# Slots of two block mixtures numbered by partition first within a group of blocks

**Profiler page.** The page is one execution under the profiler, slowest core; times in us unless marked ns, Lnnn a source line. Parts: engine busy times, 40 slices in busy tenths (PEclk is TensorE's granted clock), DMA queues, the critical chain, the costliest instruction groups (busy, mean ns, idle before and its releaser), DMA issues. The chain is left out here.

```text
span 2552.4 us, 36849 instructions
## 1 busy us (share of the span) xinstructions
PE 1642.8 (64%) x10742; PEld 1159.2 (45%) x10742; DVE 933.4 (37%) x2543; ACT 698.9 (27%) x1759; POOL 651.9 (26%) x822
## 2 busy tenths in 40 slices
PE   3699981847974569963762750388600079896694
PEld 2455541323643459963341720388600034563683
DVE  1166655553534412228766520133211111362100
ACT  0255550135531024420220010033200044552041
POOL 0000000010102322237000577422277700120414
PEclk8699995968555579985775575699955589756596
DMA  1450000500002047741000111599711110000183
GB/s 38 122 150 1 1 9 20 172 1 5 2 3 61 14 142 227 226 133 40 1 1 0 33 46 45 154 342 343 257 45 44 45 26 0 1 2 0 46 262 93
DMA packets 214431, 201.23 MB, mean 79 GB/s; under 512 B 24835, under 2 KB 187365, under 8 KB 214232
## 3 DMA queue, kind: packets, MB, share of 16 engines
q1 hardware_dynamic: 156146, 123.66, 16.4%
q0 software_dynamic: 26368, 60.47, 7.6%
q10 hardware_dynamic: 31808, 15.73, 2.1%
HBM read 150.58 MB, written 50.10 MB: 79 GB/s over the span
## 5 line engine op out<-in xcount | busy, mean ns | idle before, releaser
L2321 POOL DMA_INDIRECT slots_in<-moe_xtok,moe_slot x168 | 175.8, 1046 | 221.7 <-DVEq L2397 169.8
L2648 POOL DMA_INDIRECT gather_got<-slots_out,moe_slot x168 | 181.9, 1083 | 84.7 <-issue 50.6
L2601 DVE COPY experts_xT<-experts_x_ps 128x512 f32<-128x512 f32 (+1 forms) x68 | 42.8, 629 | 344.4 <-PE experts_x_ps L2490 344.4
L2507 PE MATMUL experts_up_ps<-experts_xT,experts_w 128*128 128x128 f32 x1088 | 143.5, 287 | 32.4 <-DMA experts_w<-in_L_ffn_W 22.3
L2507 PEld LDWEIGHTS experts_up_ps<-experts_xT,experts_w 128*128 128x128 f32 x1088 | 133.1, 200 | 40.9 <-issue 18.9
L281 ACT ACT_TABLE_LOAD x11 | 14.1, 1283 | 472.5 <-PEq L80 472.5
L2661 PE MATMUL gather_back<-ident,gather_mix 120*128 120x120 f32 x24 | 6.4, 420 | 207.9 <-DVEq L2694 207.9
L2490 PE MATMUL experts_x_ps<-ident,experts_rows 128*128 128x128 f32 x240 | 38.6, 279 | 138.5 <-DMA experts_rows<-slots_in 138.5
L1729 PE MATMUL expert_y_ps<-expert_w,expert_hid 128*90 128x128 f32 x1024 | 122.8, 273 | 0.0
L2445 POOL DMA_DIRECT2D experts_w<-in_L_ffn_W x120 | 64.8, 540 | 213.6 <-issue 212.3
L1761 ACT ACTIVATE expert_hid<-expert_hid_ps,moe_b1T 128x180 f32<-128x180 f32 x256 | 84.3, 412 | 120.8 <-PE expert_hid_ps L1717 120.8
(11 more groups left out here) (478 smaller groups left out, 3777.5 us busy)
## 6 DMA issues: line engine op xcount, KB each, us to landing
expert_w<-in_L_ffn_w SPq DMA_DIRECT2D x128, 256.0 KB, 3.5
experts_w<-in_L_ffn_W SPq DMA_DIRECT2D x104, 192.0 KB, 4.7
experts_w<-in_L_ffn_W POOLq DMA_DIRECT2D x104, 192.0 KB, 5.2
slots_in<-zeros SPq DMA_DIRECT2D x1, 13312.0 KB, 49.1
experts_rows<-slots_in SPq DMA_DIRECT2D x52, 256.0 KB, 5.7
slots_out<-experts_y ACTq DMA_DIRECT2D x52, 256.0 KB, 5.0
sink_gates<-gate_rows SPq DMA_DIRECT2D x6, 1920.0 KB, 8.2
experts_w<-in_L_ffn_W POOLq DMA_DIRECT2D x16, 514.0 KB, 4.8
```

The lines of the kernel that those rows point to most:

```text
L2321: pool.indirect_dma_start(out=slots_in, out_offset=bass.IndirectOffsetOnAxis(ap=s.slot[:, j, t:t + 1], axis=0), in_=s.xtok[:, j, :], in_of ...
L2507: mm = pe.matmul(out, w[r][:, b, f * P:(f + 1) * P], xT[p][:, b * P:(b + 1) * P], start=True, stop=True)
L2601: dve.tensor_copy(xT[r % 2][:], x_ps[:, 0:G * P]).then_inc(xT_ready, 1)
L2648: pool.indirect_dma_start(out=got[i % 2][:, q, t, :], out_offset=None, in_=slots_out, in_offset=bass.IndirectOffsetOnAxis(ap=s.slot[:, QT ...
```

**Old kernel.**

- median of three runs: 2551.9 us
- the profiled execution, its own time: 2553.89 us
- its span in the profile: 2552.4 us
- busy over the span: TensorE, VectorE, ScalarE, GpSimd: 1642.8, 933.4, 698.9, 651.9 us
- first and last transposes of rows, both mixtures (experts_x_ps): 1630.7 and 2498.4 us
- stores of results from 1650 to 1830 us (layer 2): 47 of 256 KB
- a load of rows in layer 2, 256 KB, median from issue to landing: 5.7 us
- a store of results in layer 2, 256 KB, median from issue to landing: 5.0 us

**Reference program.**

```
# layer 2: 64 experts, the best 6 for each token (the shared experts are left out here)
top_w, top_i = jax.lax.top_k(jax.nn.softmax(x @ Wr), 6)
gate = zeros(N, 64).at[arange(N)[:, None], top_i].set(top_w / top_w.sum(-1, keepdims=True))
for e in range(64):
    routed += (silu(x @ Wg[e]) * (x @ Wu[e]) @ Wd[e]) * gate[:, e:e+1]
# layer 3: 8 experts, the best 1
for e in range(8):
    oe = relu(xf @ W1[e] + b1[e]) @ W2[e] + b2[e]
    out += where(idx == e, gate_k * oe, 0.0)
```

**Patch.** The slot number of a pair is changed within its group of blocks. Before, slot `b * 128 + p` of a group was row p of block b. Now it is `p * group + b`, so that the rows of one partition p for all of the group's blocks lie side by side in DRAM. `dispatch` rearranges the bits of the number with five integer operations on VectorE, and the load of rows and the store of results are written for the new order, with one run of `group * 512` bytes for each partition. The scatter and the gather go by the same numbers as before.

```diff
     oh = c.sb("oh", [TT, QT, TOP, E])
     slot = c.sb("slot", [TT, QT, TOP])
+    slot_i, row, blk = (c.sb(n, [TT, QT, TOP], I32) for n in ("slot_i", "row", "blk"))
...
             dve.tensor_reduce(slot[:], oh[:], AX_X, ALU.add)
             dve.drain()
-            dve.tensor_copy(s.slot[:, ts(i, QT), :], slot[:])
+            dve.tensor_copy(slot_i[:], slot[:])
+            dve.drain()
+            dve.tensor_scalar(row[:], slot_i[:], P - 1, s.group.bit_length() - 1, ALU.bitwise_and, ALU.logical_shift_left)
+            dve.tensor_scalar(blk[:], slot_i[:], P.bit_length() - 1, s.group - 1, ALU.logical_shift_right, ALU.bitwise_and)
+            dve.tensor_scalar(slot_i[:], slot_i[:], ~(s.group * P - 1), None, ALU.bitwise_and)
+            dve.drain()
+            dve.tensor_tensor(row[:], row[:], blk[:], ALU.bitwise_or)
+            dve.drain()
+            dve.tensor_tensor(s.slot[:, ts(i, QT), :], slot_i[:], row[:], ALU.bitwise_or)
             dve.drain().then_inc(slots_ready, 1)
...
-            sp.dma_start(rows[r][:], slots_in[ts(n, G * P), :].rearrange("(b p) d -> p b d", p=P)).then_inc(rows_in[r], 16)
+            sp.dma_start(rows[r][:], slots_in[ts(n, G * P), :].rearrange("(p b) d -> p b d", p=P)).then_inc(rows_in[r], 16)
...
-            act.dma_start(slots_out[ts(n, G * P), :].rearrange("(b p) d -> p b d", p=P), y[p][:]).then_inc(stored[p], 16)
+            act.dma_start(slots_out[ts(n, G * P), :].rearrange("(p b) d -> p b d", p=P), y[p][:]).then_inc(stored[p], 16)
```

**After the run.** Run time stayed within half a per cent, up by 0.32%.

The changed kernel took 2557.28 us (median of nine runs, 2554.64 to 2560.4) against 2549.73 us before (nine runs, 2545.97 to 2554.04). The ratio is 1.0032, with a 95% interval of 1.0022 to 1.0042: slower by 6 to 11 us, where 10 us less had been forecast.

The account below looks back on a forecast made before the run. The prediction took the 16 DMA engines to bound the first block mixture and TensorE the second. From 2552 us it took 12.5 for fewer packets and added 2.6 for VectorE operations: about 2542 us, range 2531 to 2554.

Parts of the forecast that it names:

- What bounds the stage: First mixture, 52 groups: 16 DMA engines bound the work, share 1.06 at 345 GB/s; TensorE idle 6.5 of every 50 us.
- The saving by packets: Rows and results in the first mixture: 2 KB runs replace 512-byte runs; some 49,000 packets each save 3.7 ns.
- the 12.5 forecast: First mixture's whole stage: 12 to 13 us saved by fewer packets, entered in the sum as 12.5 us.
- The rival: Engines bound by bytes, longer packets delay weights: nothing saved, 2.6 us stay, some 5 us waits join, 2560 us; slower 0.09.
- The added operations: Five VectorE operations and three drains in each of six chunks per mixture: about 1.3 us a chunk, 2.6 us unhidden.
- Layer 3: Second mixture: TensorE busy for all of a 50 us stretch, DMA share 0.81, so nothing to be had.

**Why the prediction was wrong.**

**The measured outcome and its main cause.** The kernel became slower by 0.32% (0.22 to 0.42) because the longer packets of the stores, and together with them those of the loads, let the experts' weights land later, and in the changed kernel the weights' landing sets the pace of layer 2's experts. TensorE's wait for weights in 180 us of that stage rose from 19.4 to 24.4 us. With the packets of both loads and stores cut back to 512 bytes by a little space behind each block in SBUF, and everything else of the change kept, that wait was 10.5 us and the kernel took 0.9994 of the time before. With long stores alone it took 1.0015, with long loads alone 0.9991, with both 1.0032.

**What bounds the stage** is the step that failed. The prediction took a DMA share of 1.06 to mean that the 16 DMA engines alone bound layer 2's expert stage, so that less engine time would make the stage shorter. Its sum left out the ring of four buffers, a second bound that the longer packets made tighter. With the change the engines' share fell to 0.95 and the stage grew from 212.2 to 219.1 us, so there the engines no longer bound it and the ring did. Weights are asked for when a buffer comes free, and TensorE needs them two groups' time later, which is 7.6 us at 3.80 us a group. They landed 7.60 us after that moment before and 8.13 us after, and TensorE waits for what is too much. By the ring of four, a delay is spread over three groups: a third of the 0.53 us is 0.18 us for each group. Measured were 0.16 (3.80 to 3.96 us), 8 us over 52 groups; the stage grew by 6.9 us. With eight buffers the wait for weights fell to nearly nothing, and the same change then made the kernel 9.5 us faster (2545.0 to 2535.5).

How much of the pace before the change was the engines' stays open. With 512-byte packets eight buffers gained only 5 us (2550.0 to 2545.0), and the stretch reached about 360 GB/s at a share of 1.08 both with eight buffers and, in the new order, with four. So the engines may have stood close behind the ring, as the prediction had it.

**The saving by packets** came about. The engine time of a 256 KB store fell by 21% (14.0 to 11.0 us), where 14% had been worked out, while the weights' packets on GpSimd's queue became dearer (136 to 148 ns each). Over all queues the engine time for each MB fell by 5% (3.08 to 2.92 us, shared by 16 engines), where 11 of 189 us, 6%, had been forecast. With four buffers it shortened nothing, as TensorE waited for landings. With eight buffers the change gave 9.5 us, near the 12.5 forecast, so the reckoning may hold there; no run shows that engine time is what was saved. The Trainium skill, "DMA: Bandwidth & Descriptors", Specifications, gives 512 bytes as the least size of a transfer for line rate. The trace does not bear out that 512 bytes are enough: a store of 256 KB took 14.0 us of engine time in 512-byte packets and 11.0 in 2 KB packets.

**The rival** in the prediction was that the engines are bound by bytes, that nothing is saved, and that longer packets hold back the weights, for 5 us of waits and 2560 us in all; slower by over 0.2% had a chance of 0.09. Its second half was the cause: 5.0 us more of waiting for weights in 180 us. Its first half was not: engine time was saved, and with eight buffers and long packets the engines moved 393 GB/s. That its 2560 us lies close to the 2557.28 measured is in part luck, as the 2.6 us for added operations in it were not to be seen.

The Trainium skill, "DMA: Bandwidth & Descriptors", Queues, rings and completion order, says that each DMA engine takes turns between its queues packet by packet, a packet there being a bundle of descriptors. The landings fit that: going from short packets in both directions to long stores alone, both weight queues lose (4.4 to 5.1 us and 4.7 to 5.2) and so do the rows (5.3 to 5.8), while the stores land no later (5.2 and 5.1). But the packets of GpSimd's weights took longer in themselves as well (131 to 146 ns each), which waiting for a turn need not explain. No run separates taking turns from another way in which long writes can hold up reads, so the mechanism inside the engines stays open. Nor does any run tell why long loads cost about 4 us beside long stores and nothing alone.

**The added operations** were forecast at 1.3 us a chunk and 2.6 us on the path. They took 0.9 us in the chunk that was read, and the kernel with the new numbers and 512-byte packets was not slower than before (0.9994, 0.9986 to 1.0003), so their cost can't be seen in the time.

**Layer 3**, where nothing was expected, took 94.7 us before and 92.5 after between its first weight issue and its first gather, in one execution each. With eight buffers it went the other way with the change (93.2 to 95.4 us), so no gain is shown there.

**What to carry to other kernels.**

Before engine time is counted as time, look at which transfer the stage waits for, and follow that buffer round its ring: if the time from buffer free to landing is as long as the ring leaves for it (here 7.6 us for two groups of 3.80 us), the stage is paced by latency, and the number of buffers is a lever. In this stage longer packets of the stores, for which ScalarE had waited 1.6 us in 180, delayed the weights, which TensorE waited for; look for such a pair before a transfer gets longer packets. The same change lost 7.5 us with four buffers and won 9.5 us with eight; try it again once the wait has moved.

**What the runs showed of the hardware.**

- A busy share of the 16 DMA engines just above 1 does not tell how many bytes they move: in the same stretch of the same stage 512-byte packets gave 345 GB/s at 1.06 and 359 and 361 at 1.08, and 2 KB packets of loads and stores 393 at 1.05 with eight buffers.
- A store of 256 KB in 2 KB packets took 11.0 us of engine time, in 512-byte packets 14.0 us.
- With four buffers, long packets of loads and stores made the packets of another queue dearer: GpSimd's weights took 148 ns a packet on the engines, 136 before.
- 64 bytes of space between the blocks of an SBUF tile are enough to cut a transfer's packets to 512 bytes, with the DRAM side in one run: 25926 packets on the stores' queue where the unpadded tile had 6529.
